# Scores of two narrow attention stages computed by two 64-row halves of the TensorE array, the causal mask by quarters

### Which function is being tuned?

```python
# x: 64 sequences x 128 tokens x 128; ctx_1024: 64 x 77 x 128; 16 heads of 8
x = x + _L0_xattn_ref(_layernorm(x), ctx_1024, ctx_1024, ...)   # cross-attention, 77 keys, no mask
x = x + _L0_ffn_ref(_layernorm(x), ...)                         # latent attention, then 4 experts

def mla_attention(x, Wq, Wdkv, Wuk, Wuv, Wo, ln_g, ln_b):
    q = (x @ Wq.T).reshape(b, t, 16, 8).transpose(0, 2, 1, 3)
    latent = layernorm(x @ Wdkv.T, ln_g, ln_b)
    k = (latent @ Wuk.T).reshape(b, t, 16, 8).transpose(0, 2, 1, 3)
    v = (latent @ Wuv.T).reshape(b, t, 16, 8).transpose(0, 2, 1, 3)
    q, k = apply_rope(q), apply_rope(k)
    scores = jnp.einsum('bhqd,bhkd->bhqk', q, k) / np.sqrt(8)
    scores = jnp.where(jnp.tril(jnp.ones((t, t), dtype=bool)), scores, -jnp.inf)
    attn = jax.nn.softmax(scores, axis=-1)
    return jnp.einsum('bhqk,bhkd->bhqd', attn, v).transpose(0, 2, 1, 3).reshape(b, t, 128) @ Wo.T

x = x + _L1_xattn_ref(_layernorm(x), ctx_1024, ...)             # wide cross-attention, 8 heads of 64
x = x + _L1_ffn_ref(_layernorm(x), ...)                         # 8 experts, top 2
```

### What does the change do?

Heads are divided between the lower and the upper 64 rows of the array, 8 in each for every step, and the matmuls of the two halves alternate, each half writing its own PSUM bank. The queries `Qs` are block-diagonal over two heads instead of four, on 64 rows. The maxima are written to 8 columns of an array of 128, transposed as 128 rows, and added by 64-row matmuls with a smaller `sel`. The mask is built from 64x64 blocks: two matmuls of 256 columns for each half of the array, with weights that pick rows of the block, in place of one of 512 columns for each bank. In `scores` the mask and the product of keys and queries are issued before the wait for the transposed maxima. The stacking now lays the operands of a head at every fourth row: 12 DMAs of 32 rows for the queries, as before, and 3 DMAs of all 128 rows for the keys, where there were 12; all of them come from the SyncE queue. In the values product only the index into the exponentials changes.

```diff
-            for j in (by_pool if sent is pool_sent else range(len(by_pool), HQ)):
-                for r in range(3):
-                    if what == "q":
-                        src = (qh, qh, ql)[r]
-                        dst = Qd[32 * j + HD * r:32 * j + HD * (r + 1), p, :, j, :]
-                    else:
-                        src = (kh, kl, kh)[r]
-                        dst = Ks[32 * j + HD * r:32 * j + HD * (r + 1), p, :, :GB * NK]
-                    engine.dma_start(dst, src[32 * j:32 * j + 32, :]).then_inc(sent, 16)
+            for r in range(3):
+                if what == "q":
+                    for j in range(HQ):
+                        engine.dma_start(Qs[32 * j + r:32 * j + 32:4, p, :, j % 2, :], (qh, qh, ql)[r][32 * j:32 * j + 32, :]).then_inc(sent, 16)
+                else:
+                    engine.dma_start(Ks[r:P:4, p, :, :GB * NK], (kh, kl, kh)[r][:, :GB * NK]).then_inc(sent, 16)
 
...
-                for gg in range(2):
-                    hg = 2 * half + gg
-                    if latent:
-                        pe.matmul(pM[:, 4 * gg:4 * gg + 4, :], c["id16"][:].bitcast(BF16),
-                                  c["maskM"][:].bitcast(BF16), start=True, stop=False, skip_group_check=True)
-                    for j in range(HQ):
-                        mm = pe.matmul(pM[:, 4 * gg + j, :NK], Qd[:, p, hg, j, b * P:(b + 1) * P],
-                                       Ks[:, p, hg, b * NK:(b + 1) * NK], start=not latent, stop=True,
+                if latent:
+                    for n in range(2):
+                        for o in range(2):
+                            s, column = slice(64 * o, 64 * o + 64), slice(64 * n, 64 * n + 64)
+                            pe.matmul(pM[:, 4 * o:4 * o + 4, column], c["pickM"][s, n].bitcast(BF16),
+                                      c["maskM"][s].bitcast(BF16), start=n == 0, stop=False, skip_group_check=True)
+                for n in range(HQ):
+                    for o in range(2):
+                        s, hg = slice(64 * o, 64 * o + 64), 2 * half + n // 2
+                        mm = pe.matmul(pM[:, 4 * o + n, :NK], Qs[s, p, hg, n % 2, b * P:(b + 1) * P],
+                                       Ks[s, p, hg, b * NK:(b + 1) * NK], start=not latent, stop=True,
                                        skip_group_check=True)
                 mm.then_inc(m_ready, 1)
 
             def max_transpose(g, p, b):
                 pe.wait_ge(neg, lin(g, GB, b + 1))
-                pe.transpose(pTh[:H, :], ng[:], c["ident16"][:]).then_inc(mt_ready, 1)
+                pe.transpose(pTh[:], ng[:].rearrange("q o h s -> q (o h s)"), c["ident16"][:]).then_inc(mt_ready, 1)
 
             def scores(g, p, b, half):
 
                 wait(pe, exp_done, lin(g, 2 * GB, 2 * b + half))
+                if latent:
+                    for n in range(2):
+                        for o in range(2):
+                            s, column = slice(64 * o, 64 * o + 64), slice(64 * n, 64 * n + 64)
+                            pe.matmul(pS[:, 4 * o:4 * o + 4, column], c["pickS"][s, n].bitcast(BF16),
+                                      c["maskS"][s].bitcast(BF16), start=n == 0, stop=False, skip_group_check=True)
+                for gg in range(2):
+                    for o in range(2):
+                        s, hg = slice(64 * o, 64 * o + 64), 2 * half + gg
+                        pe.matmul(pS[:NK, 4 * o + 2 * gg:4 * o + 2 * gg + 2, :], Ks[s, p, hg, b * NK:(b + 1) * NK],
+                                  Qs[s, p, hg, :, b * P:(b + 1) * P], start=not latent and gg == 0, stop=False,
+                                  skip_group_check=True)
                 if half == 0:
                     pe.wait_ge(mt_kept, lin(g, GB, b + 1))
-                for gg in range(2):
-                    hg = 2 * half + gg
-                    pe.matmul(pS[:NK, 4 * gg:4 * gg + 4, :], Ks[:, p, hg, b * NK:(b + 1) * NK],
-                              Qd[:, p, hg, :, b * P:(b + 1) * P], start=True, stop=False, skip_group_check=True)
-                    if latent:
-                        pe.matmul(pS[:, 4 * gg:4 * gg + 4, :], c["id16"][:].bitcast(BF16),
-                                  c["maskS"][:].bitcast(BF16), start=False, stop=False, skip_group_check=True)
-                    for j in range(HQ):
-                        mm = pe.matmul(pS[:NK, 4 * gg + j, :], c["sel"][:, HQ * hg + j, :NK], mT[:, b % 2, :],
-                                       start=False, stop=(j == HQ - 1), skip_group_check=True)
+                for n in range(HQ):
+                    for o in range(2):
+                        s = slice(64 * o, 64 * o + 64)
+                        mm = pe.matmul(pS[:NK, 4 * o + n, :], c["sel"][s, 4 * half + n, :NK], mT[s, b % 2, :],
+                                       start=False, stop=n == HQ - 1, skip_group_check=True)
                 mm.then_inc(s_ready, 1)
 
...
-                        mm = pe.matmul(pV[32 * j:32 * j + HD + 1, hg, :], V[:NK, p, b, h, :], PT[:NK, b % 2, h, :],
+                        mm = pe.matmul(pV[32 * j:32 * j + HD + 1, hg, :], V[:NK, p, b, h, :], PT[:NK, b % 2, 8 * (hg // 2) + 4 * (j // 2) + 2 * (hg % 2) + j % 2, :],
...
-                dve.tensor_scalar(ng[:], mx[:], -1.0 / SHIFT, None, ALU.mult).then_inc(neg, 1)
+                dve.tensor_scalar(ng[:, :, 0:2, 0:HQ], mx[:].rearrange("q (h o n) -> q o h n", h=2, o=2), -1.0 / SHIFT, None,
+                                  ALU.mult).then_inc(neg, 1)
 
             def keep_max(g, b):
                 dve.wait_ge(mt_ready, lin(g, GB, b + 1))
                 wait(dve, s_ready, lin(g, 2 * GB, 2 * (b - 1)))
-                dve.tensor_copy(mT[:H, b % 2, :], pTh[:H, :]).then_inc(mt_kept, 1)
+                dve.tensor_copy(mT[:, b % 2, :], pTh[:]).then_inc(mt_kept, 1)
 
...
-            "ident": sb("ident", [P, P], F32), "ident16": sb("ident16", [P, P], F16), "id16": sb("identb", [P, P], U16),
-            "maskM": sb("maskM", [P, HQ, P], U16), "maskS": sb("maskS", [P, HQ, P], U16),
-            "sel": sb("sel", [P, H, P], F16), "row0": sb("row0", [P, P], F16),
+            "ident": sb("ident", [P, P], F32), "ident16": sb("ident16", [P, P], F16), "pickM": sb("pickM", [P, 2, P], U16), "pickS": sb("pickS", [P, 2, P], U16),
+            "maskM": sb("maskM", [P, HQ, P // 2], U16), "maskS": sb("maskS", [P, HQ, P // 2], U16),
+            "sel": sb("sel", [P, 2 * HQ, P], F16), "row0": sb("row0", [P, P], F16),
...
-        operand("Qd", [P, 2, HQ, HQ, TG], F16)
+        operand("Qs", [P, 2, HQ, 2, TG], F16)
         operand("Ks", [P, 2, HQ, TG], F16)
         operand("V", [P, 2, GB, H, HD + 1], F32)
-        operand("mT", [P, 2, P], F16)
+        operand("ng", [P, 2, 8, 8], F16)
...
-    sel = np.zeros((P, H, P), np.float16)
-    sel[np.arange(H), np.arange(H), :] = SHIFT
+    sel = np.zeros((P, 2 * HQ, P), np.float16)
+    for o in range(2):
+        sel[64 * o + 8 * (np.arange(8) // 4) + np.arange(8) % 4, np.arange(8), :] = SHIFT
     row0 = np.zeros((P, P), np.float16)
     row0[0] = 1
-    maskM = np.where(i[None, :] > i[:, None], f(-1e30), f(0))
+    h = P // 2
+    r = np.arange(h)
+    low, high = np.eye(h, P, dtype=f), np.eye(h, P, h, dtype=f)
+    maskM = np.where((r[None, :] > r[:, None]) | (r[:, None] == h - 1), f(-1e30), f(0))
+    maskS = np.where((r[:, None] > r[None, :]) | (r[:, None] == 0), f(-1e30), f(0))
+    pickM, pickS = np.stack([low, high], 1), np.stack([low, high], 1)
+    pickM[h - 1] = 0
+    pickM[h - 1, 1, :h] = 1
+    pickS[0] = 0
+    pickS[0, 0, h:] = 1
```

More of the change, by code:

```diff
@@ L52 @@
 SMALL = ["bq", "bk", "bv", "n1", "n2", "lg", "lb", "b1"]
-CONSTANTS = ["ident", "ident16", "id16", "maskM", "maskS", "sel", "row0", "cos", "sin", "mhalf", "euler", "zero",
+CONSTANTS = ["ident", "ident16", "pickM", "pickS", "maskM", "maskS", "sel", "row0", "cos", "sin", "mhalf", "euler", "zero",
              "first"]
@@ L147, in _ @@
             dve.memset(c["Ks"][:].bitcast(F32), 0.0).then_inc(zeroed, 1)
-            dve.memset(c["mT"][:].bitcast(F32), 0.0).then_inc(zeroed, 1)
+            dve.memset(c["ng"][:].bitcast(F32), 0.0).then_inc(zeroed, 1)
             for k in range(n):
@@ L153, in _ @@
             dve.memset(c["V"][:], 1.0).then_inc(zeroed, 1)
-            dve.wait_ge(zeroed, 5)
+            dve.wait_ge(zeroed, 4)
         @block.gpsimd
         def _(pool):
-            pool.memset(c["Qd"][:, 0].bitcast(F32), 0.0).then_inc(zeroed, 1)
-            pool.memset(c["Qd"][:, 1].bitcast(F32), 0.0).then_inc(zeroed, 1)
+            pool.memset(c["Qs"][:].bitcast(F32), 0.0).then_inc(zeroed, 1)
 def narrow_attention(nc, c, X, Y, latent):
@@ L174, in narrow_attention @@
     USES = 8 if latent else 4
-    POOL_QUERIES, POOL_KEYS = (range(1), range(1)) if latent else (range(0), range(HQ // 2))
-    N_POOL = 3 * (len(POOL_QUERIES) + len(POOL_KEYS))
-    N_SYNC = 3 * 2 * HQ - N_POOL
+    SENT = 3 * HQ + 3
     with ExitStack() as ctx:
@@ L187, in sem @@
             return nc.alloc_semaphore(f"{tag}_{name}")
```

(48 more changed lines are left out.)

### What does the profiler show before the change?

The page is one execution under the profiler, slowest core; times in us unless marked ns, Lnnn a source line. Parts: engine busy times, 40 slices in busy tenths (PEclk is TensorE's granted clock), DMA queues, the critical chain, the costliest instruction groups (busy, mean ns, idle before and its releaser), DMA issues. The chain is left out here.

```text
span 2207.9 us, 62411 instructions
## 1 busy us (share of the span) xinstructions
PE 1640.0 (74%) x21169; PEld 1204.5 (55%) x21170; DVE 1375.0 (62%) x3917; ACT 1174.9 (53%) x2974; POOL 887.4 (40%) x1024
## 2 busy tenths in 40 slices
PE   0799999929898988898524982777777776199992
PEld 0577777615665655565323871555555554078881
DVE  4567777536676766675454654576677776266665
ACT  2355555514443434343433981777777775077771
POOL 1212112033342434241385560356555565366662
PEclk9999999958999999999756995999999998599996
DMA  7101001000000000000012222000000000222227
GB/s 220 34 27 32 27 25 32 14 15 21 26 24 23 28 19 29 18 27 19 15 43 69 75 60 82 11 22 26 29 27 24 27 25 25 64 72 77 78 77 236
DMA packets 110703, 100.58 MB, mean 46 GB/s; under 512 B 22548, under 2 KB 96919, under 8 KB 110513
## 3 DMA queue, kind: packets, MB, share of 16 engines
q1 hardware_dynamic: 81360, 62.28, 9.5%
q0 software_dynamic: 19072, 30.67, 4.4%
q10 hardware_dynamic: 10080, 5.01, 0.8%
HBM read 43.54 MB, written 32.96 MB: 35 GB/s over the span
## 5 line engine op out<-in xcount | busy, mean ns | idle before, releaser
L514 ACT ACTIVATE m_PT<-m_pS 128x1024 f32<-128x1024 f32 x128 | 130.8, 1022 | 145.9 <-PE m_pS L392 145.9
L2378 POOL DMA_INDIRECT e_back<-e_out_rows,e_G x142 | 148.8, 1048 | 112.8 <-DVE e_out_rows L2445 60.6
L652 DVE TENSOR_REDUCE m_mx<-m_pM 128x8 f32<-128x1024 f32 x128 | 156.2, 1220 | 55.7 <-PE m_pM L370 55.1
L514 ACT ACTIVATE a_PT<-a_pS 77x1024 f32<-77x1024 f32 x128 | 130.6, 1020 | 68.7 <-PE a_pS L392 68.7
L1322 ACT ACTIVATE w_weights<-w_pS,w_ng 128x77 f32<-128x77 f32 x512 | 157.9, 342 | 7.5 <-DVE w_ng L1409 7.4
L1514 POOL TENSOR_TENSOR w_weights<-w_weights,w_rec 128x616 f32<-128x616 f32 x64 | 77.8, 1216 | 185.4 <-DVE w_rec L1413 185.1
L1083 POOL DMA_INDIRECT e_rows<-re_R,re_index x128 | 126.5, 989 | 54.9 <-issue 34.8
L367 PE MATMUL m_pM<-maskM,identb 128*128 128x512 bf16 x256 | 103.6, 405 | 51.1 <-DMA Ks<-m_kh 32.4
L2436 DVE TENSOR_TENSOR e_gl<-e_g,e_gh 128x512 f16<-128x512 f32 x142 | 98.3, 692 | 59.1 <-ACT e_g L2342 51.9
L652 DVE TENSOR_REDUCE a_mx<-a_pM 128x8 f32<-128x616 f32 x128 | 101.7, 794 | 40.6 <-PE a_pM L370 40.4
L756 POOL TENSOR_SCALAR a_var<-a_aggr 128x4 f32<-128x4 f32 x16 | 3.1, 193 | 292.5 <-DVE a_aggr L578 262.7
(11 more groups left out here) (390 smaller groups left out, 6169.5 us busy)
## 6 DMA issues: line engine op xcount, KB each, us to landing
e_G<-e_rows SPq DMA_DIRECT2D x106, 132.0 KB, 2.3
e_B<-e_back SPq DMA_DIRECT2D x16, 512.0 KB, 6.5
stage<-in_split SPq DMA_DIRECT2D x13, 512.0 KB, 4.6
Qd<-a_qh SPq DMA_DIRECT2D x128, 32.0 KB
e_R<-e_back SPq DMA_DIRECT2D x16, 256.0 KB, 3.7
w_stage<-in_late SPq DMA_DIRECT2D x16, 256.0 KB, 2.6
out<-X ACTq DMA_DIRECT2D x16, 256.0 KB
e_back<-e_out_rows,e_G POOLq DMA_INDIRECT x212, 2.4
```

The source lines that it names most:

```text
L514: act.activation(PT[:NK, b % 2, 8 * half:8 * half + 8, :], pS[:NK, :, :], ACT.Exp, scale=float(1.0 / np.sqrt(HD))).then_inc(exp_done, 1)
L652: dve.tensor_reduce(out=mx[:, 8 * half:8 * half + 8], in_=pM[:, :, :NK], op=ALU.max, axis=AX.X).then_inc(m_max, 1)
L2378: pool.indirect_dma_start(out=back, out_offset=bass.IndirectOffsetOnAxis(ap=G[:, r, s, D:D + 1].bitcast(I32), axis=0), in_=out_rows[:, r, ...
```

### What were the times without the change?

| what | before |
|---|---|
| time, median of 3 (lowest to highest) | 2209.64 us (2207.04 to 2221.48) |
| the profiled execution: its time, its span | 2209.68 us, 2207.9 us |
| PE busy (share of the span) | 1640.0 us (74%) |
| PE weight loads busy | 1204.5 us (55%) |
| DVE busy | 1375.0 us (62%) |
| ACT busy | 1174.9 us (53%) |
| POOL busy | 887.4 us (40%) |
| row maxima of the latent stage, DVE | 128 instructions, mean 1220 ns |
| exponentials of the latent stage, ACT | 128 instructions, mean 1022 ns |

### What happened to the run time?

Change in run time: -4.5%.

The kernel takes 2109.3 us (median of 9, 2107.0 to 2117.8), where it took 2209.2 us beside it: 0.955 of the time before, 95% interval 0.9531 to 0.9569, so 100 us less. The profile of the kernel after: its span, and the busy time of each engine (share of the span, instructions).

What follows compares the result with a forecast made beforehand. The prediction took TensorE to bound both touched stages, the cross and the latent one. From 2210 us it subtracted 90 (latent matmuls), 32 (cross matmuls) and 12 (DMAs), giving 2076 us, range 2030 to 2125.

Steps and rivals of the forecast that it cites:

- the term of the matmuls: Score and maxima matmuls on two array halves: 90 us saved in the latent stage, 32 us in the cross stage.
- the DMA term: Stacking of queries and keys: 15 queue issues instead of 18, about 12 us in all from a slightly shorter chain.
- The main cause: Cross and latent stages: 64-row matmuls on both array halves run side by side, a pair costing little more than one.
- the sum of columns: Maxima and scores on TensorE: halving their streamed columns gives back 2.1 us a latent step, 1.1 a cross step.
- how much of it reaches the end: Saved TensorE time that shortens the kernel: 1.4 of 2.1 us a latent step, 0.5 of 1.1 a cross step.
- The stall at the group's end: TensorE's wait for stacked keys, 3.16 us before: stays at 2 to 3 us, as the steps shorten too.
- The rival: Halves do not overlap and 128-row key DMAs cost four times the issue, 2 us more per group: 2275 us; slower 0.02.

### Why was the prediction right, and where it was wrong?

**The direction and the range.** 2076 us was forecast, in 2030 to 2125, and 2109.3 us measured. The saving is 100 us, not 134. That the time lies inside the range is in part luck: the term of the matmuls (122 us) was about twice too large, that of the DMAs (12 us) too small, and the two errors partly cancel. With the DMA term left at 12 and what the runs leave to the matmuls, some 58 to 75 us, the forecast would have been 2123 to 2140, at the upper end of the range or beyond it.

**The main cause is as forecast: 64-row matmuls on the two halves of the array run side by side.** In the profiles TensorE's busy time fell by 99 us in the latent stage and 39 in the cross stage, while VectorE's and ScalarE's hardly changed. With the same matmuls issued half after half the kernel took 2171.4 us, 0.981 of the time before instead of 0.955: some 58 us, 2.6 of the 4.5 points of gain, went away. That edit undoes only part of the overlap, since matmuls of the upper half start before those of the lower half are through: a latent set of maxima took 0.83 us from first to last start before the change, 0.63 half after half and 0.40 after the change. So the overlap is worth some 58 us or more. From the other side, the DMAs put back alone cost 25 to 41 us, which leaves 59 to 75 of the 100 (an estimate: each was undone alone, and what they do together was not measured).

**The step that failed is the size of the matmuls' term, 122 us.** It failed in two places. The first is the sum of columns, 2.1 us a latent step. Two sets of maxima and two of scores took 2 x (0.89 + 1.31) = 4.40 us in the trace before and take 2 x (0.55 + 0.77) = 2.64 us, and entering a set from 128-row work costs another 0.1 us in three or four places: about 1.4 us are left. Columns were counted, and not the 0.1 us at each change between 64 and 128 rows. The second is how much of it reaches the end, forecast as 1.4 us a latent step and 0.5 us a cross step. Measured are (559.7 - 495.2) / 64 = 1.0 us and (357.4 - 341.4) / 64 = 0.25 us, and in the 1.0 us there are 0.4 us by which the wait for the keys became shorter, so that about 0.6 us of the 1.4 are the matmuls' (by one profile of each kernel). TensorE's other idle time in the latent stage rose from 14 to 73 us: it waits 28 us for outputs that come by way of ScalarE and VectorE and 16 us for the rows of a norm, and waited for neither before. The means hide that the gain differs by step: within a latent group the steps changed by -1.0, -1.5, +0.2 and -2.0 us. In the third step TensorE waits for the rows of a norm, and making GpSimd's root for it earlier didn't help (0.958 against 0.955): GpSimd's 1.2 us for it then delayed the rotated keys, ScalarE behind them, and TensorE behind ScalarE (that step took 8.17 us, where it had taken 7.79). What bounds that step as a whole stays open. In the cross stage the wait for the output product, by way of ScalarE and VectorE, was part of it: with that product moved behind the values the stage took another 12 us less.

**The stall at the group's end was forecast to stay at 2 to 3 us, with 12 us in all for the DMAs; it did not stay.** The wait for the stacked keys at the 15 ends of a latent group fell from 44.2 us in all (median 2.84) to 18.2 us (median 0.66); only three of the 15 are still about 3 us. With the stacking DMAs cut and shared between two queues as before, it was 46.7 us again (median 2.87), and the kernel took 2150.9 us, 0.974 of the time before: 41 us slower (25 us by the profiled spans), with the last step of a group at 11.48 us instead of 10.14. The forecast counted 15 issues against 18, some 2 us, and set the shorter steps against them in full. But the issues of the keys come last in the queue, and they alone went from 9 in 6.4 us to 3 in 1.9 us (medians of 16 groups); nor did it reckon that a shorter stall can leave TensorE less time at half clock behind it. What it could not see in the one row is that two chains end there together: with the wait for the keys gone altogether (keys issued by GpSimd) the time did not fall, 2119.2 us, 0.957, because the wait for an output's low part, behind the latent LayerNorm on VectorE, grew from 29.6 to 44.6 us.

**The clock was left out of the sum.** The latent stage ran for 52 us at 1.2 GHz before and for 60 us after, though it is 12% shorter. Work taken off TensorE turned mostly into idle time here, and behind some of it the matmuls ran at half rate. This shows best for the mask: made whole again by 128-row matmuls, TensorE is busy for 54 us more in the latent stage, and the stage takes 495.9 instead of 495.2 us, with 38 us of idle time instead of 91 and 25 us at 1.2 GHz instead of 60. The split of the mask, 0.85 of the 2.1 us of columns counted for a latent step, is worth nothing that could be measured (0.958 against 0.955, intervals overlapping). How much of this is the clock and how much the waits isn't separated: 35 us less at half rate are worth at most 17 us (an estimate, half of them), and the wait for the keys alone fell by 13 us. The Trainium skill, TensorE: Matmul & The Clock Gate, part 1, says that the array's default is the low clock and that activity releases it; the traces agree: behind a stall of 3.21 us the granted clock fell to the lower level, four mask matmuls took 0.61 us that otherwise take 0.39, and the clock came back with work.

**The rival, that the halves would not overlap in this mix and that a 128-row DMA would cost four times the issue (2275 us),** is refuted by the trace: 4 x 256 columns in 0.23 us, and 0.58 to 0.60 us for the issue of a key DMA of 128 rows, where one of 32 rows took 0.67 us.

**Open:** the cross stage gained 16 us, and issuing the halves in turn and cutting the DMAs as before each gave back only 4 of them. The first of these says little there, since half after half a set of cross maxima still took 0.13 us, where it took 0.25 before and 0.12 after. The earlier issue of mask and products, before the wait for the transposed maxima, was not undone by itself; it can have given little directly, for in the kernel before TensorE stood idle in front of the scores for 0.6 us in the whole cross stage and for none in the latent one.

### What carries over to other kernels?

Packing small-contraction matmuls on two row halves takes half of their columns off TensorE, but count 0.1 us for each change between 64-row and 128-row work, and price the gain step by step: a step held by another engine's chain gives nothing. Where a stall drops TensorE's clock, the price of the stall is its length plus the slow work behind it, and columns taken off TensorE elsewhere may only make more idle time. Judge a stall by all of its occurrences, and not by the one row that looks like the one before. For a transfer that comes last in a queue, count its own issues and not the queue's. An experiment that changes the order of matmuls undoes their overlap only as far as the trace shows it. Before removing a wait, look for the chain that runs beside it and ends at nearly the same time.

### What did the runs show of the hardware?

- The change from 64-row to 128-row matmuls costs about 0.1 us beyond the columns (4 pairs of 128 columns: the next matmul starts after 0.22 us if it is on 64 rows, 0.32 us if it is on 128), and the way back as much.
- The issue of a DMA on the SyncE queue took 0.58 to 0.60 us for 128 rows (128 KB written) and mostly 0.67 us for 32 rows (32 KB): between these two it goes by the number of DMAs, not by their size.
- Matmuls on one half of the array start before matmuls on the other half that were issued ahead of them. With the halves issued in turn, masks of the upper half start at 640.77 us, and products of the lower half that stand ahead of them at 640.82 us and later. It holds for different products too: in one latent step of the kernel after, a 64-row projection of 512 columns on the lower half starts at 609.53, 609.75 and 609.97 us, and mask matmuls that are issued behind it start at 609.65 and 609.77 us.
- TensorE busy for 54 us more in a window of 505 us cost the latent stage 0.7 us, with the granted clock at 0.97 instead of 0.93 and idle time of 38 us instead of 91.
